# Cross-attention's out product over 28 tiles of 128 rows, with the inverse row sums exchanged through memory

**Profiler page.** How to read it: one execution, slowest core, us unless ns; L and a number is a source line. 1 busy time by engine, 2 the same in 40 slices (tenths; PEclk the granted TensorE clock), 3 DMA queues, 4 the chain that set the end, 5 groups by cost and what they waited for, 6 DMA issues and landing times.

```text
span 1407.5 us, 28532 instructions
## 1 busy us (share of the span) xinstructions
PE 1381.1 (98%) x10017; PEld 1208.2 (86%) x10017; DVE 922.0 (66%) x1911; ACT 733.0 (52%) x1989; POOL 570.2 (41%) x475
## 2 busy tenths in 40 slices
PE   7999999999999999999999999999999999999997
PEld 3677777777899999999999988999999999999775
DVE  4589999999667667765777673345443454536687
ACT  4588888888565666566655554222222222322232
POOL 2567767776575656656565620000000000010264
PEclk9999999999999999999999999999999999999999
DMA  7114322336386877676769553011010100000353
GB/s 213 39 43 107 105 81 76 104 105 172 100 230 192 223 201 214 172 230 195 218 178 266 157 156 100 0 27 26 0 27 0 26 13 20 30 1 31 105 186 122
DMA packets 133463, 157.94 MB, mean 112 GB/s; under 512 B 62688, under 2 KB 70880, under 8 KB 133392
## 3 DMA queue, kind: packets, MB, share of 16 engines
q1 hardware_dynamic: 133392, 157.01, 39.7%
HBM read 105.61 MB, written 35.78 MB: 100 GB/s over the span
## 4 chain that ended last, share of the span: by engine, by line
PE 65%; issue 3%; POOL 2%; DVE 2%; ACT 0%; DMA 0%; POOLq 0%; DVEq 0%; ACTq 0%
PE banks L1528 16%; PE banks L1557 11%; PE banks L1023 9%; PE banks L1007 9%; PE banks L1036 6%; PE banks L1559 6%; PE banks L992 5%; PE banks L977 1%; POOL o_r L2103 1%; PE banks L1989 1%; PE banks L1053 1%; POOL o_rstd L2111 1%; DVE s_dot L1222 1%; PE banks L2020 0%; DMA x_scratch<-a_xn 0%
## 5 line engine op out<-in xcount | busy, mean ns | idle before, releaser
L461 ACT ACTIVATE s_p<-banks,a_nmax 112x224 f32<-112x224 f32 (+1 forms) x512 | 198.5, 413 | 58.3 <-DVE a_nmax L572 58.2
L759 POOL TENSOR_TENSOR s_p<-s_p,a_rinv 112x896 f32<-112x896 f32 (+1 forms) x128 | 164.7, 1308 | 116.7 <-DVE a_rinv L580 113.6
L1502 POOL CAST m_hi<-w_raw 128x2048 fp32r<-128x2048 f32 x1 | 2.3, 2267 | 407.8 <-PE banks L1528 407.8
L1645 ACT ACTIVATE f_gate<-f_gate 128x448 f32<-128x448 f32 x90 | 52.2, 580 | 198.5 <-DVE f_gate L1768 198.5
L1765 DVE TENSOR_TENSOR f_gate<-banks,f_xg_early 128x448 f32<-128x448 f32 x45 | 28.1, 624 | 189.6 <-PE banks L1559 189.6
L1369 POOL TENSOR_TENSOR x_cx_lo<-s_cx_raw,x_cx_hi 125x512 fp32r<-125x512 f32 x96 | 121.3, 1301 | 31.1 <-ACT x_cx_hi L1136 31.0
L571 DVE TENSOR_REDUCE a_nmax<-banks 112x1 f32<-112x224 f32 x256 | 97.8, 382 | 23.2 <-PE banks L277 22.4
L461 ACT ACTIVATION_READ_ACCUMULATOR s_p<-banks,a_nmax 112x1 f32 x512 | 111.7, 218 | 0.0
L294 PEld LDWEIGHTS banks<-identity,s_p 112*112 112x112 f32 x768 | 87.7, 134 | 21.6 <-issue 2.1
L294 PE MATMUL banks<-identity,s_p 112*112 112x112 f32 x768 | 105.0, 260 | 1.2 <-POOL s_p L759 0.7
L1362 POOL TENSOR_TENSOR s_ct<-s_ct_raw,s_ct 128x750 fp32r<-128x750 f32 x60 | 98.5, 1676 | 0.2 <-ACT s_ct L1111 0.2
(11 more groups left out here) (255 smaller groups left out, 3720.4 us busy)
## 6 DMA issues: line engine op xcount, KB each, us to landing
s_ct_raw<-in_ct SPq DMA_DIRECT2D x16, 1500.0 KB, 6.7
s_cx_raw<-in_cx SPq DMA_DIRECT2D x16, 1344.0 KB
a_xt<-in_xt SPq DMA_DIRECT2D x16, 448.0 KB, 6.2
a_xrow<-in_x SPq DMA_DIRECT2D x16, 448.0 KB, 5.7
a_xres<-in_x SPq DMA_DIRECT2D x16, 448.0 KB, 6.4
x_scratch<-a_xn SPq DMA_DIRECT2D x16, 448.0 KB, 3.3
x_scratch<-x_xn SPq DMA_DIRECT2D x16, 448.0 KB, 4.6
x_halves<-x_halves SPq DMA_DIRECT2D x16, 448.0 KB, 3.1
```

Source lines behind the costliest of these rows:

```text
L461: e = act.activation((p1 if c else p0)[:, g, h, :], src, ACT.Exp, bias=nmax[:, g % 2, c, h:h + 1], accum_out=rsum[:, g % 2, c, h:h + 1])
L759: pool.tensor_tensor(p[:, g, :, :], p[:, g, :, :], inv, ALU.mult).then_inc(norm_done, 1)
```

**Starting point.**

- time, median of 3: 1410.64 us
- profiled execution: 1409.47 us, span 1407.5 us
- granted TensorE clock, mean: 0.997 of full
- TensorE matmul busy: 1381.1 us, 98% of the span
- VectorE / ScalarE / GpSimd busy: 922.0 / 733.0 / 570.2 us
- chain that ended last, share of TensorE: 65%
- `out` matmuls (L1036) on that chain: 6% of the span

**Computes.**

```python
def xattn(x, ctx):
    q = x @ Wq.T + bq
    k = ctx @ Wk.T + bk
    v = ctx @ Wv.T + bv
    attn = softmax(q @ k.T)          # 224 x 750 per batch
    return attn @ v
x = layernorm(x + xattn(x, ctx))     # row by row
```

**Change tried.** The rows of four batches (896) are taken as 7 tiles of 128 rows. The steps of a group of four make 1, 2, 2 and 2 of them (`OF`); columns of `ot` that do not fill a tile stay in a ring of three slots (`SLOT`, `PUT`) until the next step. As a row of a tile then lies on another partition than its softmax sum, ScalarE's queue stores the inverse sums to memory and loads them by tile. The residual rows of x1 are loaded again by tile, and GpSimd adds the bias in place after `power`. The row dots are made one step ahead, from the rows that were loaded for the split into halves. In the second step of a group ScalarE rounds the next columns between the two exponentials. The stores of x2 go by tile. A few semaphores are merged.

```diff
+        OF = ((0, 1), (1, 3), (3, 5), (5, 7))
+        SLOT = ((0,), (1, 2), (0, 1), (2, 0))
+        PUT = (((0, T, 0),), ((0, 160, T), (160, T, 0)), ((0, T, 64),), ((0, 96, 288), (96, T, 0)))
...
+            def residual_rows(b, at):
+                wait(sp, r_done, TC * b)
+                sp.dma_start(x1b[:, 0:rows(at), :], tiles_of(x1_rows, at)).then_inc(x1b_in, 16)
...
-                for c in rows:
+                for c in some[0:n]:
+                    slot = slice(128 * SLOT[q][c], 128 * SLOT[q][c] + 128)
                     i = 0
                     for y, w in ((ot_hi, wv_hi), (ot_hi, wv_lo), (ot_lo, wv_hi)):
                         for k in range(KC):
-                            mm = pe.matmul(ps_h[0:R, c, :], y[:, k, c * R:c * R + R], w[:, k, :],
-                                           start=(i == 0), stop=(i == 3 * KC - 1))
+                            mm = pe.matmul(ps_h[:, c, :], y[:, k, slot], w[:, k, :], start=(i == 0), stop=(i == 3 * KC - 1))
                             i += 1
-                    mm.then_inc(out_done, 1)
+                    mm.then_inc(out_done, TC // n)
...
+            def store_inverse(b):
+                wait(act, rinv_done, b + 1)
+                with nc.allow_non_contiguous_dma(reason="one value per row"):
+                    act.dma_start(rinv_scratch[b].rearrange("(c p) -> p c", p=R), rinv[:]).then_inc(rinv_stored, 16)
+
+            def inverse_rows(b, at):
+                i, q = four(at)
+                wait(act, rinv_stored, 16 * (b + 1))
+                with nc.allow_non_contiguous_dma(reason="one value per row"):
+                    act.dma_start(rinv_rows[:, q % 2, 0:rows(at)], rinv_dram[i][128 * OF[q][0]:128 * OF[q][1]].rearrange("(n p) -> p n", p=128))\
+                       .then_inc(rinv_in, 16)
...
                 for half in range(2):
                     wait(act, ot_done, 2 * b + half + 1)
-                    act.activation(ot_hi[:, 2 * half:2 * half + 2, :], ps_g[:, half, 0:2 * T], ACT.Copy).then_inc(oth_done, 1)
+                    for first, end, place in PUT[q]:
+                        a = act.activation(ot_hi[:, 2 * half:2 * half + 2, place:place + end - first], ot_columns(half, first, end), ACT.Copy)
+                    a.then_inc(oth_done, 1)
...
                 for c in range(TC):
+                    if c == 1 and between:
+                        x1th(b + 1)
                     wait(act, max_done, TC * b + c + 1)
...
                 if within(b - 1, B):
                     pth(b - 1)
+                    store_inverse(b - 1)
...
+                if within(b - 1, B):
+                    inverse_rows(b - 1, (i, q - 1))
+                between = q == 1 and not (isinstance(b, int) and b == 1)
...
-                    dve.tensor_tensor_reduce(out=dot[:], in0=x1_raw[odd][:, c, :], in1=kbias[:], scale=1.0, scalar=0.0,
+                    dve.tensor_tensor_reduce(out=dot[:], in0=(x1_raw[1] if own else ahead)[:, c, :], in1=kbias[:], scale=1.0, scalar=0.0,
...
-                    dve.scalar_tensor_tensor(out=r[:, c, :], in0=ps_h[0:R, c, :], scalar=rinv[:, c:c + 1], in1=x1b[:, odd, c, :],
-                                             op0=ALU.mult, op1=ALU.add).then_inc(r_done, 1)
+                wait(dve, rinv_in, 16 * (b + 1))
+                for c in some[0:n]:
+                    wait(dve, out_done, TC * b + TC // n * (c + 1))
+                    dve.scalar_tensor_tensor(out=r[:, c, :], in0=ps_h[:, c, :], scalar=rinv_rows[:, q % 2, c:c + 1], in1=x1b[:, c, :],
+                                             op0=ALU.mult, op1=ALU.add).then_inc(r_done, TC // n)
...
-                if within(b, B) and not (isinstance(b, int) and b == 0):
-                    row_bias(b, odd)
+                if isinstance(b, int) and b == 1:
+                    row_bias(1, 1)
+                elif within(b + 1, B) and not (isinstance(b, int) and b == 0):
+                    row_bias(b + 1, 1 - q % 2)
...
-                if within(b, B):
-                    residual_bias(i, odd)
+            def step(i, q):
+                b = 4 * i + q
+                if within(b, B) and not (isinstance(b, int) and b == 0):
                     ctl(b)
                 if within(b - 2, B):
-                    power(b - 2)
+                    power(b - 2, (i, q - 2))
+                if within(b - 1, B):
+                    residual_bias(b - 1, (i, q - 1))
                 if within(b, B):
                     cxl(b)
```

More of the change, by code:

```diff
@@ L846, in cross_attention @@
         rinv = sb("rinv", [R, TC])
-        p = sb("p", [R, TC, TX])
         pt_hi = sb("pt_hi", [XR, XC, T], F32R)
         pt_lo = sb("pt_lo", [XR, XC, T], F32R)
[L850 to L858, removed]
+        ot_hi = sb("ot_hi", [128, KC, 3 * 128], F32R)
+        ot_lo = sb("ot_lo", [128, KC, 3 * 128], F32R)
+        rinv_rows = sb("rinv_rows", [128, 2, TC])
+        r = sb("r", [128, TC, D])
+        stats = sb("stats", [128, TC, 6])
+        mv = sb("mv", [128, TC, 2])
+        veps = sb("veps", [128, TC, 1])
+        rstd = sb("rstd", [128, TC, 1])
+        xn = sb("xn", [128, TC, D])
+        halves = sb("halves", [128, TC, 2, D], U16)
         ps_s, ps_g, ps_h = banks[:, 0:4, :], banks[:, 4:6, :], banks[:, 6:8, :]
@@ L899, in cross_attention, with ot_columns @@
         halves_done, halves_stored = opening.halves_done, opening.halves_stored
+        def ot_columns(half, first, end):
+            return ps_g[:, half, 0:2 * T].rearrange("p (k t) -> p k t", k=2)[:, :, first:end]
         def pair(bank, k):
             return bank[:, k // 2, (k % 2) * T:(k % 2) * T + T]
-        def store(sp, b):
+        OF = ((0, 1), (1, 3), (3, 5), (5, 7))
+        SLOT = ((0,), (1, 2), (0, 1), (2, 0))
+        PUT = (((0, T, 0),), ((0, 160, T), (160, T, 0)), ((0, T, 64),), ((0, 96, 288), (96, T, 0)))
@@ new lines, in cross_attention, with four, rows @@
+        x1_rows = x1.rearrange("(i q) t d -> i (q t) d", q=4)
+        x2_rows = x2.rearrange("(i q) t d -> i (q t) d", q=4)
+        half_rows = x2_halves.rearrange("(i q) t d -> i (q t) d", q=4)
+        rinv_dram = rinv_scratch.rearrange("(i q) t -> i (q t)", q=4)
+        def four(b):
+            i, q = (b // 4, b % 4) if isinstance(b, int) else b
+            return (i, q) if q >= 0 else (i - 1, q + 4)
+        def rows(b):
+            _, q = four(b)
+            return OF[q][1] - OF[q][0]
@@ L907, in store, with tiles_of @@
+        def tiles_of(flat, b):
+            i, q = four(b)
+            return flat[i][128 * OF[q][0]:128 * OF[q][1]].rearrange("(n p) d -> p n d", p=128)
+        def store(sp, b, at=None):
+            at = b if at is None else at
+            i, q = four(at)
+            n = rows(at)
             sp.wait_ge(xn_done, TC * (b + 1))
-            sp.dma_start(x2[b].rearrange("(c p) d -> p c d", p=R), xn[:]).then_inc(stored, 16)
+            sp.dma_start(tiles_of(x2_rows, at), xn[:, 0:n, :]).then_inc(stored, 16)
@@ L909, in store @@
             sp.wait_ge(halves_done, b + 1)
-            sp.dma_start(x2_halves[b].rearrange("(c p w) d -> p c w d", p=R, w=2), halves[:]).then_inc(halves_stored, 16)
+            sp.dma_start(half_rows[i][256 * OF[q][0]:256 * OF[q][1]].rearrange("(n p w) d -> p n w d", p=128, w=2),
+                         halves[:, 0:n, :, :]).then_inc(halves_stored, 16)
         def sync(sp):
[L913 to L918, removed]
@@ L941, in loads @@
                     if within(b + 2, B):
+                        wait(sp, rowbias_done, b + 2)
                         rows_ahead(b + 2)
@@ L948, in sync @@
                 loads(b, b % 2)
[L949 to L952, removed]
+            with sp.Fori(1, B // 4 - 1) as i:
+                for q in range(4):
+                    loads(4 * i + q, q % 2, (i, q))
+            for b in range(B - 4, B - 1):
+                loads(b, b % 2)
             for i, name in enumerate(("wi_t", "wf_t")):
@@ L1026, in s, with out @@
                     mm.then_inc(s_done, 1)
-            def out(b, rows=range(TC)):
-                if rows[0] == 0:
+            def out(b, at, some=range(TC)):
+                _, q = four(at)
+                n = len(SLOT[q])
+                if some[0] == 0:
                     wait(pe, otl_done, b + 1)
                     wait(pe, ztl_done, min(b + 2, B) if isinstance(b, int) else b + 2)
-                for c in rows:
+                for c in some[0:n]:
+                    slot = slice(128 * SLOT[q][c], 128 * SLOT[q][c] + 128)
                     i = 0
@@ L1068, in step @@
                 if isinstance(b, int) and b == B:
-                    out(B - 2, range(1, TC))
+                    out(B - 2, B - 2, range(1, TC))
                 if within(b - 1, B):
@@ L1074, in step, with separate @@
                 if isinstance(b, int) and b == B - 1:
-                    out(b - 1, range(0, 1))
+                    out(b - 1, b - 1, range(0, 1))
                 elif within(b - 1, B):
-                    out(b - 1)
```

(172 more changed lines are left out.)

89 lines of the change are left out of this document (44 added, 45 removed).

**Forecast.** TensorE was taken to bound the kernel where the change acts, so time taken out of its stream comes off the end: 1410.6 - 11.2 + 1.3 = 1400.7 us, range 1396.5 to 1418.

**Outcome.** New time over old: 0.9969, so close to no change.

The changed kernel took 1406.54 us (median of 9 runs, 1403.68 to 1410.79) against 1410.69 us (9 runs, 1409.54 to 1412.74): a ratio of 0.9969, 95% interval 0.9956 to 0.9982. The gain is 4.15 us; the forecast was 9.9. The profiled execution of the changed kernel took 1403.68 us (span 1401.7 us), at the low end of these runs.

A forecast was written before the change was run, and what follows sets the result against it.

The forecast's parts named there:

- a tile less is worth its matmuls: Out product: 28 tiles of 12 matmuls in place of 32, 0.233 us a matmul; the 48 that go save 11.2 us.
- the term for the ends of the stage: Charges on TensorE: 0.1 us at each of four turns, 0.6 us in step 1, 0.3 us at the last tiles; 1.3 us.
- the rounding behind the exponential: Step 1, where ScalarE still rounds its columns after the exponential: a charge of 0.6 us.
- the exchange of the inverse sums: Has half a step to land; its issue takes ScalarE a few tenths ahead of the context's rounding, which has slack.
- both branches: Norms end near 718.5 us, nothing lost; or starve until near 723.7, out product 3.3 us late in 14 steps, about 1445 us.
- dots and norms: VectorE beside GpSimd's subtractions: dots' end stays about where it was; norms end near 718.5 instead of 715.2 us, costing nothing.

**Why the direction was right and the size was not.**

- **Right: a tile less is worth its matmuls.** The forecast took 12 matmuls at 0.233 us, 2.8 us a tile, less 0.1 us for the exponential that the transposes then wait for. Over the twelve steps between the transposes of batches 2 and 14, three tiles went and 7.98 us with them, 2.66 us each. 128 columns of weights cost nothing beside 112: four matmuls still start 0.93 us apart.

- **Wrong: the term for the ends of the stage.** It was 1.3 us for all edges, built from exponentials and roundings; loads that come late were put at nothing. In the profiled execution of the changed kernel three new waits of TensorE, all in the first and last steps, were 6.0 us. Loads that are late for a TensorE that comes sooner are the main cause of the missing gain: with the rows of batch 3 asked for behind the transposed columns of batch 2, and two weights of 1 MB each behind the columns of batch 15, the kernel took 1401.21 us against 1405.74 us on the same chip. That is 9.6 us under the kernel before, where 9.9 us were forecast.

  At batch 15 TensorE waited 2.43 us, and two causes meet. The halves from which the columns are read (the batch's rows of x1, split into 16-bit halves and stored to memory for the transposing load) took 15.77 us to get there, against 5.2 us in the kernel before with the same weights beside them, and landed in 8.0 us when the exchange was left out; and with the two weights in front the columns took 11.0 us, against 8.7 us with the weights behind them (one trace each). TensorE arrives 7.1 us sooner than before. Leaving out the exchange alone, or moving the two weights behind the columns alone, took this wait away.

  At batch 2 TensorE waited 1.94 us. The queue of loads works in order; in step 1 the change makes it wait for the row dots ahead of these columns, so they are asked for at 405.29 us instead of 400.52 us, and ScalarE stood 0.67 us for them. The rest of that wait is the next point. The third wait, 1.62 us, is for the low part of the context in step 1.

- **Too small: the rounding behind the exponential.** The forecast gave 0.6 us to step 1, where ScalarE still rounds the next columns after the last exponential. In three executions in which these columns had landed in time TensorE waited 1.15 to 1.16 us there: rounding (0.94 us), subtraction (1.09 us) and the residual that stands behind it on VectorE (0.74 us) follow one another, and TensorE has 12 transposes (1.56 us) to do meanwhile. Whether the residual ahead of the subtraction would shorten this was not tried.

- **Wrong by omission: what a wait costs.** A wait was counted as its length. In another execution of the changed kernel the granted clock was 0.50, the lower level of 1.2 GHz, after a wait of 1.89 us, and 16 matmuls took 4.51 us in place of 2.95 us; the same happened after 3.48 us near batch 15. In the first profiled execution waits of 1.94 and 2.43 us left it at 1.00. The Trainium skill's "TensorE: Matmul & The Clock Gate" (Part 1) says that the clock is halved or full by how busy TensorE has been recently; the traces agree, with 0.50 behind those waits and 1.00 in the busy stretches.

- **Half wrong: the exchange of the inverse sums.** It was given half a step to land, slack on ScalarE, and no effect on other loads. It landed in 2.5 to 7.3 us, and VectorE's residual waited for TensorE and not for it. Leaving it out alone did not lower the time, 1406.18 us against 1405.74 us, and with the new order of loads it was 1399.94 us against 1401.21 us, which the runs don't part. But it lengthens the other transfers (halves took up to 15.9 us to memory, against 5.1 us in the kernel before), and so has a part in the wait at batch 15; when it was left out alone, TensorE waited 4.43 us at batch 2 in place of 1.94 us, with the clock at 0.50 behind that, which took the gain back.

- **Wrong in both branches, at no cost: dots and norms.** The forecast had the dots end where they did and the norms either slip in between GpSimd's subtractions or starve until they end, the latter for 1445 us. In the step at 698 us the first dot took 0.68 us and the second 2.17 us, where the first had lasted 7.26 us, and the bias add waited 4.70 us for its rows, so that GpSimd stood still while the two norms ran in 1.00 us. That the dots got faster because the bias add had left the head of GpSimd's order is likely, and was not tested. That the norms cost nothing was right by luck: the gap they found was a wait for rows that the forecast did not have.

- **Still open:** TensorE's wait for the low part of the context in step 1 was 1.62 and 1.89 us in the two traces of the changed kernel, absent in one trace without the exchange and 1.04 us in another, which had the new order of loads as well. What is late is a load: the keys' context of batch 1 landed 11.1 us after its issue, against 8.5 us before, and in the two traces without the exchange after 9.0 and 10.6 us. The next load of the context goes out 4.5 us behind it, where 7.2 us lay between them before. Whether that or the exchange delays it was not separated.

**What to carry to other kernels.**

When work is taken out of the engine that bounds, ask which loads were just in time for the old pace, and look at the first and last steps by themselves: here the middle gave 2.66 us a tile, and the ends took more than half of it back. On a queue that works in order, a load that must wait for a computation goes behind the loads that the bounding engine needs next. Ask also what a small new transfer does to the large ones beside it. A wait of the bounding TensorE may cost more than its length, as the clock can drop behind it.

**What the runs showed that was not expected.**

5,104 packets of 4 bytes in eleven steps moved 0.02 MB and took 1.1% of the DMA engines' time themselves, yet the main queue's share for the same 62 MB was 91.5% with them and 73.0% without. The Trainium skill's "DMA: Bandwidth & Descriptors" (Queues, rings and completion order) says that each DMA engine takes turns between its queues, packet by packet. The traces agree in so far as the packets of the main queue took longer in the kernels that use the second queue: 88.7 to 91.5% in five traces with it, 71.6 to 74.1% in three without. A store of 448 KB that took 5.1 us in the kernel before took 15.9 us in two of the five. TensorE between 430 and 760 us showed no wait in the first trace with the exchange, at a share of 0.92 of the DMA engines; in two others it waited 0.79 and 0.35 us there, behind such stores.

The clock's drop behind short waits was not expected either: 0.50 from 406 to 408 us after a wait of 1.89 us in one execution, 0.50 from 416 to 420 us after 4.43 us in another, and 1.00 after 1.94 us in a third. With only the rows of batch 3 moved it was 0.55 from 782 to 784 us after 1.98 us, and with only the weights moved 0.50 from 420 to 424 us after 2.62 us.
